# An attention and expert layer on one core: setup loads, masks, step order and expert buffers rearranged

## Chip, cores, metric

One core of a Trainium2 chip. The time is device microseconds of one execution, median of three runs.

## The reference

Three residual sublayers on x (16 sequences of 64 rows, 256 wide), 1024 rows in all:

```
x = x + cross_attention(layernorm(x), ctx, seg)   # latent keys and values, 16 heads,
                                                  # rotary part of 64; key k is seen by a
                                                  # row of segment q only if q-8 <= k <= q
x = x + causal_attention(layernorm(x))            # 16 heads of 16, bias
x = x + experts(layernorm(x))                     # router, top 4 of 64 experts (256-64-256,
                                                  # gated) and 2 shared ones (256-256-256)
```

## The kernel before

Rows are worked on in eight tiles of 128 (two sequences). Each tile passes three stages: x (cross attention), a (self attention) and b/c (router, slots, scatter of rows to experts), skewed by one tile each: a pass of the loop holds stage x of tile t, a of t-1, b of t-2 and c of t-3. The first three passes are written out, the other five are a hardware loop, and two more finish a, b, c. Every engine (TensorE `pe`, VectorE `dve`, ScalarE `act`, GpSimd `pool`) runs its own steps of a pass in one hand-written list, `ORDER` (L79 to L83); the finishing passes have `LAST_ORDER` and `END_ORDER`. A pair such as ("x", 9.5) names a step; an engine that has no function for it skips it. Engines meet at counting semaphores.

Steps of x, with what they do: 1 turn the context on TensorE, x_norm on VectorE; 2 turn the normalised tile; 3 key latents; 4 query latents; 5 turn the latents to rows; 6 rotary keys; 6.5 and 8 rotary queries, halves 0 and 1, which VectorE rotates (`x_rope`) in 7.5 and 8; 7 combined queries; 9 and 9.5 turn the halves of the rotary queries (`x_qt`), which ScalarE copies into QTr (L1069); 8 on ScalarE copies the tile's mask (L1047); 10 and 11 scores of the tile's two sequences (`x_s`, L1303 and L1311, each waits for keys, queries, both halves of QTr and the mask) and `x_soft` (maximum L752, subtraction L755, exponential L1084); 12 and 14 turn the weights; 13 and 15 their products with the latents (L1333) and `x_on`; 16 and 17 turn the results; ("y", 18) combined output projection (L1350). Steps of a: 0 statistics, 0.5 norm, 1 turn, 2 query and key projection (L1366, copied by ScalarE in L1104 and L1108), 3 values (L1121 on ScalarE) and the bias addition on GpSimd (L577), 4 scores, 4.5 maximum, 4.6 subtraction, 4.7 exponential (L1126), 5 turn, 6 products. Steps of b: 1, 2 output; 3 norm; 4 turn; 5 logits; 6, 6.5 choice of experts; 7, 7.5, 9 ranks and slots. c 1 scatters the rows, c 2 the row numbers.

In pass 0 there are setup products as well. `form_uqk` (four products groups, in step x 7 of TensorE) makes combined query weights, copied by VectorE (`keep`, L661). The steps ("s", 0 to 3), `s_uvo`, make combined output weights; the first waits for `ld_late` (nine large loads). VectorE's part of ("s", 1) also takes the statistics of tiles 1 to 7 (L697). VectorE makes the band masks (`band_masks`, L642 to L654) behind the rotary keys of tile 0; SyncE's queue then swaps the mask's two halves (L417). It reaches this only when it has issued its loads, the last of which is the context of tile 1 (L413).

The expert stage follows. The rows of each expert lie in blocks of 64 in device memory, 128 blocks in 16 groups of 8 (NQ); the first 8 groups are the experts' own blocks, the other 8 hold extra blocks whose experts are known only at run time. A group needs its tokens (512 KB, four buffers `x_blk`) and its weights (1.57 MB, WBUF buffers `w_blk`). Results go out by 64 indirect GpSimd scatters (L619) from four buffers `y_blk`. SyncE issues the loads in this order (L477 to L481):

```
for g in range(NQ):
    if g + QBUF < NQ:
        load_tokens(g + QBUF)
    if g + WBUF < NQ:
        load_own(g + WBUF) if g + WBUF < NQ_OWN else load_more(g + WBUF)
```

`load_tokens(g)` waits until group g-4's tokens are turned (L1190), `load_own` and `load_more` until the down products (L1531) of group g-WBUF are done. `load_own` is one issue, `load_more` eight, behind a load of expert numbers into registers. `ld_res` says on which semaphore a final load counts.

## Time and profile before

| | us |
|---|---|
| median of 3 runs | 485.62 (485.35 to 487.57) |
| the profiled execution, its own time | 484.57 |
| its span, first to last instruction | 482.8 |
| TensorE busy | 418.9 (87%) |
| VectorE busy | 291.8 (60%) |
| GpSimd busy | 173.7 (36%) |
| ScalarE busy | 151.3 (31%) |
| mean granted TensorE clock, share of full | 0.944 |

Times in rows are from the span's start. A group of instructions is given with its line in the kernel, its engine, what it writes and reads, and how often. The brackets at a row's end give how long its engine was idle before it and what released it.

### The profile page before, as it was taken

The page shows a single profiled execution, that of the slowest core. Times are in us where ns is not written, and L with a number is a line of the kernel's source. Part 1 is how long each engine was busy: PE and PEld are TensorE (multiplying, and loading weights), DVE is VectorE, ACT ScalarE, POOL GpSimd, SP SyncE. Part 2 cuts the span into 40 slices and gives each one's busy share as a digit, 9 for nine tenths or more (in the row PEclk, how much of TensorE's full clock was granted, in tenths as well). Part 3 has the DMA queues.
Part 4 walks back from the last instruction along what each step waited for, and adds up shares of the span by engine and source line. Part 5 has one row for each costly group of instructions (what it writes and reads, how often), then busy time and mean ns, then how long its engine had stood idle before and what let it go on. Part 6 is the DMA issues. An engine that isn't in the chain of part 4 may idle for free.

```text
span 482.8 us, 11222 instructions
## 1 busy us (share of the span) xinstructions
PE 418.9 (87%) x4287; PEld 350.9 (73%) x4287; DVE 291.8 (60%) x813; ACT 151.3 (31%) x287; POOL 173.7 (36%) x239
## 2 busy tenths in 40 slices
PE   1758999999999999999999998987769978879764
PEld 0535877878788788788887887776558766668653
DVE  0278356359869868678698693565586533435327
ACT  1012235344345254444352452422032311222000
POOL 4001002020262460551633615425603765666720
PEclk9979599999999999999999998989979988889897
DMA  8930794000010100104500137107255999980056
GB/s 262 332 73 2 296 402 155 23 1 3 34 35 1 59 6 22 43 0 138 189 0 22 29 123 262 44 21 284 91 173 195 369 378 377 377 303 16 2 188 247
DMA packets 45794, 67.34 MB, mean 139 GB/s; under 512 B 8521, under 2 KB 40281, under 8 KB 44736
## 3 DMA queue, kind: packets, MB, share of 16 engines
q1 hardware_dynamic: 38560, 57.72, 34.7%
q0 software_dynamic: 5632, 8.43, 5.1%
q10 hardware_dynamic: 1568, 0.73, 0.7%
q8 instruction: 23, 0.38, 0.3%
q14 instruction: 11, 0.09, 0.1%
HBM read 48.70 MB, written 22.07 MB: 147 GB/s over the span
## 4 chain that ended last, share of the span: by engine, by line
PE 51%; DVE 19%; SPq 8%; issue 8%; DMA 6%; POOL 4%; ACT 2%; ACTq 1%; POOLq 0%; DVEq 0%
PE ps L1190 9%; SPq L458 6%; PE ps L1350 6%; PE ps L1311 6%; PE ps L1366 3%; PE ps L1411 3%; PE ps L1285 3%; PE ps L1333 3%; POOL token_results L619 3%; DVE x_max L752 3%; PE ps L1466 2%; PE ps L1273 2%; PE ps L1456 2%; DVE pool_b L755 2%; DMA xpT<-expert_tokens 2%
## 5 line engine op out<-in xcount | busy, mean ns | idle before, releaser
L557 POOL TENSOR_TENSOR rstd<-rstd,half_neg 128x1 f32<-128x1 f32 x8 | 4.5, 560 | 130.6 <-DVE rstd L682 130.6
L752 DVE TENSOR_REDUCE x_max<-ps 128x8 f32<-128x1024 f32 x16 | 19.6, 1224 | 28.1 <-PE ps L1311 28.1
L599 POOL DMA_INDIRECT row_of_slot<-row_now,slot_now x32 | 32.2, 1006 | 8.6 <-issue 8.5
L1456 PE MATMUL ps<-xT,big 128*128 128x256 f32 x128 | 32.5, 412 | 1.7 <-DVE OT L986 1.7
L1333 PEld LDWEIGHTS ps<-kv_nat,xpT 128*128 128x128 f32 x256 | 31.7, 205 | 1.5 <-issue 1.5
L1333 PE MATMUL ps<-kv_nat,xpT 128*128 128x65 f32 x256 | 32.6, 290 | 0.1
L590 POOL DMA_INDIRECT expert_tokens<-rn,slot_now x28 | 29.8, 1064 | 7.9 <-issue 7.9
L1084 ACT ACTIVATE pool_b<-pool_b 128x1024 f32<-128x1024 f32 x16 | 16.9, 1057 | 45.0 <-DVE pool_b L755 45.0
L1456 PEld LDWEIGHTS ps<-xT,big 128*128 128x128 f32 x128 | 26.2, 208 | 5.9 <-issue 1.9
L1350 PE MATMUL ps<-pool_a,OT 128*128 128x256 f32 x128 | 29.5, 384 | 0.0
L1350 PEld LDWEIGHTS ps<-pool_a,OT 128*128 128x128 f32 x128 | 24.0, 193 | 3.2 <-ACT OT L1096 0.2
L1311 PE MATMUL ps<-early,QTn 64*64 64x128 f32 x512 | 26.3, 275 | 0.0
L564 POOL TENSOR_TENSOR pool_c<-pool_d,quarter 128x256 f32<-128x256 f32 x32 | 18.7, 617 | 20.0 <-ACT pool_d L1104 20.0
L1169 ACT COPY rt_b<-ps 128x1024 f32<-128x1024 f32 x16 | 16.2, 1012 | 30.1 <-PE ps L1190 30.1
L1311 PE MATMUL ps<-early,QTr 64*64 64x128 f32 x512 | 25.5, 269 | 0.0
L619 POOL DMA_INDIRECT token_results<-QR,row_u x16 | 15.9, 991 | 22.8 <-DVE QR L986 17.3
L1190 PE MATMUL ps<-ident,pool_b 128*128 128x128 f32 x128 | 17.5, 279 | 4.5 <-ACT pool_b L1084 4.5
L1175 ACT ACTIVATE w_qkvT<-ps 128x256 f32<-128x256 f32 x16 | 6.2, 384 | 44.9 <-PE ps L1517 41.4
L973 DVE TENSOR_TENSOR w_qkvT<-w_qkvT,ps 128x512 f32<-128x512 f32 x16 | 11.0, 687 | 15.1 <-ACT w_qkvT L1175 15.0
L755 DVE TENSOR_TENSOR pool_b<-ps,x_max 128x1024 f32<-128x1024 f32 x16 | 19.6, 1224 | 0.5
L1190 PE MATMUL ps<-ident,ON 128*128 128x128 f32 x96 | 14.9, 304 | 5.6 <-DMA ON<-expert_tokens 4.2
L619 POOL DMA_INDIRECT token_results<-OT,row_u x16 | 15.8, 985 | 10.4 <-DVE OT L986 6.1
(270 smaller groups left out, 1017.1 us busy)
## 6 DMA issues: line engine op xcount, KB each, us to landing
expert_tokens<-big SPq DMA_DIRECT2D x8, 1024.0 KB, 9.4
big<-in_experts_dram SPq DMA_DIRECT2D x3, 1536.0 KB
big<-in_experts_dram SPq DMA_DIRECT2D x24, 192.0 KB
xpT<-expert_tokens SPq DMA_DIRECT2D x8, 512.0 KB
early<-in_ctx_dram SPq DMA_DIRECT2D x8, 256.0 KB, 2.8
...
```

Of the source, the lines that this page charges most:

```text
L458: sp.dma_start(w_blk[k][:, j, :], w_exp[bass.ds(e, 1), :, :].rearrange("o p n -> p (o n)")).then_inc(ld_exp[k], 16)
L564: last = g.tensor_tensor(qbd[:, b, c, :, :], qT[:, c, b * LQ:(b + 1) * LQ].unsqueeze(1).to_broadcast([P, P // SD // 2, LQ]), quarter[:, :] ...
L590: g.indirect_dma_start(out=xs, out_offset=bass.IndirectOffsetOnAxis(ap=slot_now[:, j:j + 1], axis=0), in_=normed(t), in_offset=None).then_ ...
L599: g.indirect_dma_start(out=row_table, out_offset=bass.IndirectOffsetOnAxis(ap=slot_now[:, j:j + 1], axis=0), in_=row_now[:, j:j + 1], in_o ...
L619: g.indirect_dma_start(out=y_rows, out_offset=bass.IndirectOffsetOnAxis(ap=row_u[:, u:u + 1], axis=0), in_=y_blk[k][:, j * D:(j + 1) * D], ...
L752: v.tensor_reduce(x_max[:, b, :], s, AX.X, ALU.max).then_inc(S[f"x_mx{b}"], 1)
L755: v.tensor_tensor(xp[:, b, :, :], s, x_max[:, b, :].unsqueeze(2).to_broadcast([P, HPAIR, LK]), ALU.subtract).then_inc(S[f"x_sub{b}"], 1)
L1190: return m.transpose(dst, src, ident[0:src.shape[0], 0:src.shape[0]])
L1311: last = m.matmul(bank(2 * b + a)[half[r ^ a], h * LK:(h + 1) * LK], query[kind][half[r], 4 * a + h, LQ * b:LQ * b + LQ], key[kind][half[r ...
L1333: last = m.matmul(bank(k)[:, h * w:(h + 1) * w], xpT[:, b, 4 * n + h, :], kv_nat[:, b, :], start=True, stop=True)
L1350: last = m.matmul(bank(4)[:, 0:D], OT[:, k, par, :, :], uvo_sb[:, k, par, :], start=(n == 0), stop=(n == H // 2 - 1))
L1456: last = m.matmul(bank(2 * part + k)[:, 2 * P * n:2 * P * n + 2 * P], w[:, k, c, P * n:P * n + P], xT[:, c, 2 * v:2 * v + 2, :], start=(c ...
```

## The change

- WBUF is 8. The eighth weight buffer is a new array `queries`, of which QTn, QTr and QR are now parts. The token, result and diagonal buffers that lay in these or next to them lie in other arrays (`extra`, `is_all`, `both`, `logit`, `chosen`, `w_outT`). Group 7's weights are loaded behind group 6's, once the last tile's scores are done.
- The key latent weights are loaded once and copied on the chip; rows of w_kvc and w_dq are read as pairs (512 and 768 bytes in one piece instead of 256 and 384), with the turns of context and tile permuted to suit. w_dq, w_qr and the rotary query table go first on SyncE's queue. The semaphores are split so that each step waits for its own loads.
- The band masks are made by GpSimd behind the first tile's reciprocal root; the copies of the combined query weights are made by ScalarE; the zero fill by GpSimd in ("s", 3).
- ORDER is new, and so ("s", 0) stands between ("x", 9) and ("x", 9.5), and ("s", 1) in front of ("x", 10).

The diff without context; declarations of semaphores and MASKS = 5 for 8 are left out.

```diff
--- before.py
+++ after.py
...
-WBUF = 7
+WBUF = 8
...
-ORDER = [("x", 1), ("y", 18), ("a", 0), ("x", 2), ("x", 3), ("c", 1), ("x", 4), ("a", 0.5), ("x", 6), ("x", 7.5),
- ("b", 1), ("x", 6.5), ("x", 5), ("x", 8), ("b", 2), ("a", 1), ("x", 7), ("x", 9), ("x", 9.5), ("b", 3),
- ("a", 2), ("c", 2), ("s", 0), ("a", 3), ("x", 10), ("s", 1), ("b", 4), ("x", 11), ("s", 2), ("x", 12.5),
- ("a", 4), ("a", 4.5), ("x", 12), ("b", 5), ("b", 6), ("s", 3), ("x", 14), ("b", 6.5), ("a", 4.6), ("x", 13),
- ("x", 15), ("b", 7), ("a", 4.7), ("a", 5), ("x", 17), ("b", 7.5), ("b", 9), ("x", 16), ("a", 6)]
+ORDER = [("x", 1), ("y", 18), ("a", 0), ("b", 1), ("x", 2), ("x", 3), ("x", 4), ("a", 0.5), ("c", 1), ("b", 2),
+ ("x", 6), ("x", 7.5), ("x", 5), ("x", 6.5), ("a", 1), ("x", 7), ("x", 8), ("x", 9), ("b", 3), ("a", 2),
+ ("s", 0), ("x", 9.5), ("a", 3), ("s", 1), ("x", 10), ("c", 2), ("x", 11), ("b", 4), ("s", 2), ("a", 4),
+ ("x", 12.5), ("b", 5), ("s", 3), ("a", 4.5), ("b", 6), ("a", 4.6), ("x", 12), ("x", 14), ("b", 6.5),
+ ("x", 13), ("x", 15), ("a", 4.7), ("b", 7), ("a", 5), ("x", 16), ("b", 7.5), ("b", 9), ("x", 17), ("a", 6)]
...
-QR = sb("QR", [P, H, R])
-QTn, QTr = (sb(n, [P, HPAIR, P]) for n in ("QTn", "QTr"))
+queries = sb("queries", [P, WQ])
+QTn, QTr = (queries[:, 1024 * n:1024 * n + 1024].rearrange("p (h q) -> p h q", h=HPAIR) for n in range(2))
+QR = queries[:, 2048:3072].rearrange("p (h r) -> p h r", h=H)
...
-comb = sb("comb", [P, NT, E])
+both = sb("both", [P, 2, NT * E])
+comb, picked = (both[:, n, :].rearrange("p (t e) -> p t e", t=NT) for n in range(2))
-picked = sb("picked", [P, NT, E])
...
-    pool_c[:, :], pool_d[:, 0:WQ], early[:, :])]
+    pool_c[:, :], pool_d[:, 0:WQ], early[:, :], queries[:, :])]
-x_blk = [QTn[:, :, :].rearrange("p a b -> p (a b)"), xpT_flat[:, 0:1024], xpT_flat[:, 1024:2048],
+x_blk = [extra[:, :], xpT_flat[:, 0:1024], xpT_flat[:, 1024:2048],
-diag = [m[:, :, :].rearrange("p t e -> p (t e)").rearrange("p (j n) -> p j n", j=TOPK) for m in (
-    comb, picked, chosen)]
-y_blk = [QR[:, :, :].rearrange("p a b -> p (a b)"), QTr[:, :, :].rearrange("p a b -> p (a b)"), extra[:, :],
+diag = [m[:, :, :].rearrange("p a b -> p (a b)").rearrange("p (j n) -> p j n", j=TOPK) for m in (
+    logit, chosen, w_outT)]
+xT_q = rt_b[:, :, :].rearrange("p h r -> p (h r)")
+is_all = sb("is_all", [P, NT, TOPK, E])
+is_flat = is_all[:, :, :, :].rearrange("p t j e -> p (t j e)")
+y_blk = [is_flat[:, 0:1024], is_flat[:, 1024:2048], both[:, :, :].rearrange("p a b -> p (a b)"),
-xT_q = rt_b[:, :, :].rearrange("p h r -> p (h r)")
-is_all = sb("is_all", [P, NT, TOPK, E])
...
@@ @block.sync
+    sp.dma_start(w_dq_sb[:, :, :], w_dq.rearrange("(p c) n -> p c n", c=DC)).then_inc(ld_w2, 16)
+    sp.dma_start(w_qr_sb[:, :], w_qr).then_inc(ld_w2, 16)
+    sp.dma_start(rope_q_sb[:, :, :], rope_q).then_inc(ld_small, 16)
-    sp.dma_start(w_qr_sb[:, :], w_qr).then_inc(ld_w1, 16)
...
@@ block.sync, loads of the first groups' weights
+    load_own(7)
...
@@ block.gpsimd
+    def band_masks():
+        pool.wait_ge(ld_seg, 16)
+        g.tensor_copy(seg_f[:, :], seg_i[:, :]).then_inc(masks, 1)
+        pool.wait_ge(masks, 1)
+        dist = xp[:, 0, :, :].rearrange("p h k -> p (h k)").rearrange("p (t k) -> p t k", t=NT)
+        dist2 = ON[:, :, :, :].rearrange("p a b c -> p (a b c)").rearrange("p (t k) -> p t k", t=NT)
+        g.tensor_tensor(dist, key_iota[:, :].unsqueeze(1).to_broadcast([P, NT, LK]),
+                        seg_f[:, :].unsqueeze(2).to_broadcast([P, NT, LK]), ALU.subtract).then_inc(masks, 1)
+        pool.wait_ge(masks, 2)
+        g.tensor_scalar(dist2, dist, 0.0, NEG, ALU.is_gt, ALU.mult).then_inc(masks, 1)
+        pool.wait_ge(masks, 3)
+        g.tensor_scalar(dist, dist, float(-LOOKBACK), NEG, ALU.is_lt, ALU.mult).then_inc(masks, 1)
+        pool.wait_ge(masks, 4)
+        g.tensor_tensor(neg_mask[:, :, 0, :], dist, dist2, ALU.add).then_inc(masks, 1)
+    def x_first(t):
+        if isinstance(t, int) and t == 0:
+            x_rstds(0)
+            band_masks()
+    def s_zeros(n):
+        if n == 1:
+            x_rstds(1)
+        if n == 3:
+            pool.wait_ge(su_ev, SETUP)
+            g.memset(zeros, 0.0).then_inc(su_ev, 1)
...
@@ block.gpsimd
-        ("x", 1): lambda t: x_rstds(0) if isinstance(t, int) and t == 0 else None,
-        "s": lambda n: x_rstds(1) if n == 1 else None,
+        ("x", 1): x_first, "s": s_zeros,
...
@@ block.vector
-        dve.wait_ge(ld_w2, 80)
+        dve.wait_ge(ld_kv, 48)
+        v.tensor_copy(w_kvc_sb[:, :, 1, :], w_kvc_sb[:, :, 0, :]).then_inc(key_weights, 1)
-        v.tensor_copy(w_kr2[upper, :, :], twice(w_kr_sb[upper, :])).then_inc(masks, 1)
-        v.tensor_scalar(w_kr2[lower, :, 0:HALF], twice(w_kr_sb[lower, HALF:R]), -1.0, None, ALU.mult).then_inc(masks, 1)
-        v.tensor_copy(w_kr2[lower, :, HALF:R], twice(w_kr_sb[lower, 0:HALF])).then_inc(masks, 1)
-    def band_masks():
-        dve.wait_ge(ld_small, 64)
+        v.tensor_copy(w_kr2[upper, :, :], twice(w_kr_sb[upper, :])).then_inc(key_weights, 1)
+        v.tensor_scalar(w_kr2[lower, :, 0:HALF], twice(w_kr_sb[lower, HALF:R]), -1.0, None, ALU.mult).then_inc(key_weights, 1)
+        v.tensor_copy(w_kr2[lower, :, HALF:R], twice(w_kr_sb[lower, 0:HALF])).then_inc(key_weights, 1)
-        v.tensor_copy(seg_f[:, :], seg_i[:, :]).then_inc(masks, 1)
-        dve.wait_ge(masks, 4)
-        dist = xp[:, 0, :, :].rearrange("p h k -> p (h k)").rearrange("p (t k) -> p t k", t=NT)
-        dist2 = rt_b[:, :, :].rearrange("p h r -> p (h r)").rearrange("p (t k) -> p t k", t=NT)
-        v.tensor_tensor(dist, key_iota[:, :].unsqueeze(1).to_broadcast([P, NT, LK]),
-                        seg_f[:, :].unsqueeze(2).to_broadcast([P, NT, LK]), ALU.subtract).then_inc(masks, 1)
-        dve.wait_ge(masks, 5)
-        v.tensor_scalar(dist2, dist, 0.0, NEG, ALU.is_gt, ALU.mult).then_inc(masks, 1)
-        v.tensor_scalar(dist, dist, float(-LOOKBACK), NEG, ALU.is_lt, ALU.mult).then_inc(masks, 1)
-        dve.wait_ge(masks, 7)
-        v.tensor_tensor(neg_mask[:, :, 0, :], dist, dist2, ALU.add).then_inc(masks, 1)
-        dve.wait_ge(masks, MASKS)
...
@@ block.vector, s_uvo
-            v.memset(zeros, 0.0).then_inc(su_ev, 1)
...
@@ block.vector, x_kr
-            dve.wait_ge(ld_small, 64)
+            dve.wait_ge(ld_small, 48)
-        if isinstance(t, int) and t == 0:
-            for g in range(4):
-                keep(g, form_uqk(g))
-            band_masks()
...
@@ block.scalar, its loads
-            (w_kvc_sb[:, :, 0, :], w_kvc.rearrange("(c p) n -> p c n", p=P), ld_w2),
-            (w_kvc_sb[:, :, 1, :], w_kvc.rearrange("(c p) n -> p c n", p=P), ld_w2),
-            (w_dq_sb[:, :, :], w_dq.rearrange("(c p) n -> p c n", p=P), ld_w2),
-            (w_kr_sb[0:KVC, :], w_kr, ld_w2), (w_kr_sb[KVC:P, :], w_kr, ld_w2),
-            (rope_k_sb[0:R, :, :], rope_k, ld_small), (rope_k_sb[R:P, :, :], rope_k, ld_small),
-            (seg_i[:, :], seg, ld_small), (rope_q_sb[:, :, :], rope_q, ld_small)):
+            (w_kvc_sb[:, :, 0, :], w_kvc.rearrange("(p c) n -> p c n", c=DC), ld_kv),
+            (w_kr_sb[0:KVC, :], w_kr, ld_kv), (w_kr_sb[KVC:P, :], w_kr, ld_kv),
+            (seg_i[:, :], seg, ld_seg), (rope_k_sb[0:R, :, :], rope_k, ld_small),
+            (rope_k_sb[R:P, :, :], rope_k, ld_small)):
...
@@ block.scalar
+        if isinstance(t, int) and t == 0:
+            for g in range(4):
+                _, dst, src = form_uqk(g)
+                act.wait_ge(su_pe, g + 1)
+                s.copy(dst, src).then_inc(su_ev, 1)
...
@@ block.tensor, x_ctxT and x_nT
-                last = tr(bank(0)[:, (c * BT + b) * P:(c * BT + b + 1) * P], ctx_sb[:, b, c * P:(c + 1) * P])
+                last = tr(bank(0)[:, (c * BT + b) * P:(c * BT + b + 1) * P],
+                          ctx_sb[:, b, :].rearrange("p (n c) -> p c n", c=DC)[:, c, :])
-            last = tr(bank(1)[:, c * P:(c + 1) * P], xn[:, c * P:(c + 1) * P])
+            last = tr(bank(1)[:, c * P:(c + 1) * P], xn[:, :].rearrange("p (n c) -> p c n", c=DC)[:, c, :])
-            pe.wait_ge(ld_w2, 80)
-            pe.wait_ge(masks, 3)
+            pe.wait_ge(key_weights, 4)
...
@@ block.tensor, x_qcT
+        if isinstance(t, int) and t == 0:
+            pe.wait_ge(ld_w2, 32)
...
@@ block.tensor, x_q
+            pe.wait_ge(ld_w1, 32)
...
@@ block.tensor, x_qr
-            if isinstance(t, int) and t == 0:
-                pe.wait_ge(ld_w1, 48)
```

## Rows read from the trace of the kernel before

**Rows 1.** Timeline of TensorE, start and second tile: start us, us, what [idle before <-releaser]

```profile
14.09 2.05 PE L1234 MATMUL ps<-early 128*128 128x256 f32 x4 [6.95 <-DVE w_kr L636]
...
35.43 0.60 PE L1303 MATMUL ps<-mask_now,pick 64*128 64x512 bf16 x2
...
47.73 1.09 PE L1190 MATMUL ps<-ident,pool_b 128*128 128x128 f32 x8 [2.35 <-ACT pool_b L1084]
...
48.78 6.35 PE L1333 MATMUL ps<-kv_nat,xpT 128*128 128x65 f32 x32
...
56.27 1.97 PE L1190 MATMUL ps<-ident,ON 128*128 128x128 f32 x8 [1.14 <-DVE ON L768]
...
58.91 4.14 PE L1350 MATMUL ps<-pool_a,OT 128*128 128x256 f32 x16
...
83.42 3.76 PE L1333 MATMUL ps<-kv_nat,xpT 128*128 128x65 f32 x32
```

**Rows 2.** Timeline of VectorE, first tile

```profile
27.08 1.23 DVE L654 TENSOR_TENSOR extra<-pool_b,rt_b 128x1024 bf16<-128x1024 f32 x1
...
38.01 1.23 DVE L752 TENSOR_REDUCE x_max<-ps 128x8 f32<-128x1024 f32 x1 [1.77 <-PE ps L1311]
...
40.41 2.37 DVE L697 BATCH_NORM_STATS2 x_stats<-x_sb 128x6 f32<-128x256 f32 x7
...
44.11 1.22 DVE L752 TENSOR_REDUCE x_max<-ps 128x8 f32<-128x1024 f32 x1
```

**Rows 3.** Stretches: us, busy (x count) of PE, PEld, DVE, ACT, POOL; PEclk, DMA share, GB/s

```profile
48.00:59.00 11.00, 9.86 (x53) 9.29 (x51) 4.21 (x11) 2.78 (x6) 0.00 (x0) 0.57 0.68 277
...
190.00:222.80 32.80, 32.26 (x349) 27.61 (x349) 25.36 (x83) 14.46 (x30) 13.13 (x18) 1.00 0.08 25
...
378.00:430.00 52.00, 42.48 (x610) 35.76 (x608) 21.16 (x27) 11.56 (x17) 33.08 (x35) 0.90 1.06 373
```

**Rows 4.** Timeline of TensorE, one steady tile

```profile
201.92 1.95 PE L1366 MATMUL ps<-pool_d,w_qkvT 128*128 128x128 f32 x16
...
204.67 0.39 PE L1303 MATMUL ps<-mask_now,pick 64*128 64x512 bf16 x2
...
213.33 1.09 PE L1190 MATMUL ps<-ident,pool_b 128*128 128x128 f32 x8 [0.23 <-ACT pool_b L1084]
...
218.44 1.09 PE L1190 MATMUL ps<-ident,pool_c 128*128 128x128 f32 x8 [0.25 <-ACT pool_c L1126]
```

**Rows 5.** Loads of a group's tokens (source L439): what TensorE idled for, us, times

```profile
  PE ps L1190: 10.2, 7
```

**Rows 6.** Timeline of TensorE, expert groups 12 to 14

```profile
430.69 1.23 PE L1190 MATMUL ps<-ident,xpT 128*128 128x128 f32 x8 [1.77 <-DMA xpT<-expert_tokens]
...
431.84 1.98 PE L1531 MATMUL ps<-pool_c,w_qkvT 64*64 64x128 f32 x32
...
438.06 1.10 PE L1531 MATMUL ps<-pool_d,w_qkvT 64*64 64x128 f32 x32
```

**Rows 7.** Stretch behind the first loads, columns as in rows 3

```profile
25.00:27.00 2.00, 1.24 (x12) 1.05 (x10) 1.97 (x3) 0.00 (x0) 0.00 (x0) 1.00 0.55 159
```

**Rows 8.** GpSimd's bias addition (source L577): duration ns min/median/max

```profile
L577 POOL TENSOR_TENSOR x_sb<-x_sb,bout_sb x8: 724/734/743, 76.1 to 302.0; 128x256 f32 x5, 128x256 f32<-128x256 f32 x3
```

**Rows 9.** Timeline of SyncE's queue, start

```profile
21.62 0.43 SPq L413 DMA_DIRECT2D early<-in_ctx_dram  x1
...
28.34 1.39 SPq L417 DMA_DIRECT2D extra<-extra  x2
```

**Rows 10.** Timeline of ScalarE, start

```profile
31.93 0.41 ACT L1047 COPY mask_now<-extra 128x256 bf16<-128x256 bf16 x1 [11.69 <-DMA extra<-extra]
```

**Rows 11.** Timeline of ScalarE, one steady tile

```profile
202.15 1.08 ACT L1069 COPY QTr<-ps 128x512 f32<-128x512 f32 x2
...
203.99 0.62 ACT L1104 ACTIVATE pool_d<-ps,bqk_sb 128x128 f32<-128x128 f32 x2 [0.76 <-PE ps L1366]
...
205.00 0.75 ACT L1121 COPY pool_d<-ps 64x256 f32<-64x256 f32 x2
```

8 lines of the change are left out of this document (4 added, 4 removed).

## The prediction

> **What bounds the kernel now.** I read the page, then the stretches, the chain of waits, and each engine's timeline. Three regimes follow each other. (1) *The start*, up to the first combined projection at 58.91 [rows 1]: TensorE waits. It stands until 14.09 for the small key weights. Then it follows VectorE, which builds the masks, rotates the queries, and puts statistics of seven tiles (2.37) and a setup copy between its two softmax parts (38.01 and 44.11) [rows 2]. The transposes of the second part start at 47.73 after 2.35 us idle; the granted clock from 48 to 59 is 0.57 [rows 3], and 32 products take 6.35 instead of the next tile's 3.76 [rows 1]. (2) *The steady tiles*, 32.8 us each: TensorE is busy 32.26 of 32.80 at clock 1.00 [rows 3]; its only stalls are 0.23 and 0.25 [rows 4]. An order can win little there. (3) *The sixteen expert groups*: from 378 to 430 the DMA share is 1.06 at 373 GB/s [rows 3], and TensorE waits 10.2 us in seven pieces for tokens [rows 5]. The last piece ends at 430.69 [rows 6]; from there the chain of waits runs over GpSimd's scatters. The rest (the last two tiles' routing, the final sums) is not touched.
>
> **The start, step by step.** *Small loads.* Key weights are read once instead of twice, in rows twice as long, and w_dq moves to SP's queue; VectorE gets one more small copy. Key products can then start as soon as the first tile is normalised and copied, at some 8 us, and at worst stay at 14.09. The value hardly matters, for two later gates hold: the late loads (setup step 0 now stands between the two turns of the rotary queries, so TensorE stops there until they have landed), and the swapped mask. All loads share one path that is busy until about 26 (share 0.55 between 25 and 27) [rows 7]. Behind the late ones only three small loads stand, so I put their landing at 24.5.
> *Masks to GpSimd.* VectorE loses a cast, two two-input operations of 1.23 [rows 2] and two one-input ones. GpSimd takes 0.734 for 128x256 [rows 8], so 2.9 for 128x1024 as upper bound, and VectorE's 1.23 as lower: four take 5 to 12 us. Begun at 7 to 13, with the segment ids, they end between 12 and 25; I take 19, near the upper price but with ids at 7.5. SP issues its last load at 21.62 [rows 9], so it reaches the swap at 22.1 and the masks are hidden under its queue; above that, each late microsecond counts. GpSimd's next power is due behind 30.
> *The rule against this step:* GPSIMD Engine Reference of the Trainium skill, section 4.1 Engine selection, gives elementwise work to VectorE, as two-input operations are about twice slower on GPSIMD. By it the two operations of 1.23 cost 2.5 each, the masks still end before 22, and the sum stays; the row's 2.9 against 1.23 is somewhat worse.
> *Swap and mask.* From the swap's issue at 28.34 to the mask's copy at 31.93 are 3.6 us [rows 9, 10]. Issued at 22.1 it lands at 25.7 with nothing before it, at 29.7 if it starts only when the path is dry; I take 27.3, as little is queued by then. Three ScalarE copies behind it (0.41, and 1.08 for two [rows 10, 11]) put the first scores at 28.8. The copies of the combined query weights, now on ScalarE, are long done; they cost less than VectorE's and lie in TensorE's shadow.
> *Softmax.* VectorE's first maximum starts 2.6 after the scores (35.43 to 38.01 [rows 1, 2]): 31.4, if statistics and setup copies are behind it. These start when step 0's products can be copied (27.2) and take 3.6 (from 40.4 to 44.1 [rows 2]): done at 30.8. From the first maximum to the second transposes were 9.7 us, of which 3.6 are these statistics and a copy; they no longer stand between, so 6.1: 37.5 instead of 47.73, **-10.2**. TensorE fills its wait with setup steps 2 and 3 and has no gap of 2.35, so I expect the upper clock level (1.00, 2.4 GHz) and 3.76 for 6.35: **-2.6**. The first half is turned before the second now, so behind the last division stand one turn and one copy instead of two: 1.5 of the 2.64 between 56.27 and 58.91 [rows 1]: **-1.1**. Start: -13.9. Bounds: -8.9 (swap at 29.7, low clock, hence 2.4 and 2.6 less) and -14.5. GpSimd's zero fill lies beside TensorE's products; if it were late, only SP's zero writes would be, which nothing reads before the first scatter two tiles on.
>
> **The steady tiles.** TensorE does the same work in another order. The attention's subtraction now stands before the choice of experts on VectorE, so its exponential is ready earlier and the 0.25 goes; the router's transposes stand behind the second scores, so the 0.23 falls to 0.1. But the second half of the turned rotary queries is copied on ScalarE behind the four query and key copies, and all heads' scores wait for it. Those start 2.07 after the projection's start (201.92 to 203.99), the next in line starts at 205.00, and the half takes 0.54: 3.6 [rows 4, 11]. TensorE has projection and values (201.92 to 204.67, 2.75) and four transposes (half of 1.09) to do: 3.3 [rows 1, 4]. With a release's few hundredths it stalls 0.4 to 0.5. Net 0.5 + 0.1 - 0.48 = **+0.1 a tile, +0.7 for seven**. Bounds: -0.45 a tile with no new stall, +0.6 if the later second rotation adds to it: -3 to +4. On GpSimd the token scatter keeps its place, and the row scatter now waits behind the bias addition (0.734), needed only a tile later. Group 7's weights go behind group 6's in front of the last tile's end, 1.57 MB in an almost idle stretch: nothing.
>
> **The expert groups.** One would expect one load less in the saturated stretch, 1.57 MB / 373 GB/s = 4.2 us [rows 3]. Not so throughout. SP issues the tokens of group g+4 and then the weights of group g+7, now g+8. Before, the weights of 7, 8, 9, ... stand ahead of the tokens of 5, 6, 7; now those of 8, 9, 10. Up to the tokens of 12 as many bytes stand ahead as before; only those of 13 to 15 have one load less. And group 7's weights were one issue, group 8's are eight behind a register load, so the first of these tokens are issued later. The waits up to group 12 stay. The one before 430.69 (1.77) goes, and the down products behind it take 1.10, as at 438.06, instead of 1.98 [rows 6]: -2.6 on TensorE. GpSimd, which from there works without a break, ends as much earlier: **-2.6**. Bounds: 0 (token 12 late through SP's longer train) and -4.2.
>
> **Sum.** 484.57 (span 482.8 and 1.8 around it) - 13.9 + 0.7 - 2.6 = 468.8. The median of the runs is 1.05 higher, 485.62: I predict **469.8**.
>
> **Rivals.** (a) *A late gate at the start.* Late loads, masks at their upper price or a swap behind a full path come 2 to 5 us later, and the clock stays low: the start gives 6 to 9 instead of 13.9: 474 to 478. For it: everything passes one full path. Against: SP has issued all by 22. Chance 0.2. (b) *The eighth buffer frees the token queue after all*: all 10.2 us of waits go [rows 5], 7.6 more than forecast: 462. Against: the order of the queue and the share of 1.06. Chance 0.08. A smaller form (-4.2 there, no new stall in the tiles) gives 464 to 466, 0.15. (c) *Slower.* The second turned copy holds the scores of every tile. At its worst TensorE stands from the values' end through half and projection copies, 2.2 us in each of seven tiles, and such gaps bring the low clock, as the 2.35 did (0.57, 6.35 for 3.76), another 2 to 3: 15 and 20 on 469.8 give up to 505, 491 with half of the clock's part. It decides from 2.6 us a tile on; the rows allow 0.5. Chance 0.04. (d) *The start stays as it is*, since landing alone rules it: 484. Against: masks and statistics leave VectorE's path for certain. 0.03. The forecast has 0.5.
>
> **Numbers.** The range takes the forecast with its bounds, the smaller form of (b), and (a): 463 to 478; (b) in full, (c) and (d) are outside. A measurement of this kernel tells 0.5% (2.4 us) from no change. Faster by more 0.93, within 0.03, slower 0.04.
>
> **What would show it.** Key products at about 8 instead of 14.09; TensorE idle before setup step 0 until 24 to 25; the mask's copy near 27; the first combined projection near 45, at a clock near 1.00. In each tile a stall of some 0.5 before the scores and none before the attention's transposes. In the groups, waits for tokens up to 12 as before and none from 13. It is wrong if the mask's copy comes after 30, if a tile takes over 33.5, or if the token waits vanish altogether.

## The result, and the profile after

The changed kernel takes 469.16 us (median of 4 runs, 465.44 to 470.23); on the same chip the kernel before takes 485.49 us. The ratio is 0.9645, interval 0.9581 to 0.971. In a later batch of five rounds the same kernel took 472.16 us (468.36 to 472.66), ratio 0.9686, interval 0.9649 to 0.9722. Both lie in the forecast's range of 463 to 478, 0.6 below and 2.4 above its 469.8. Ratios, unlike medians, are taken over runs in the faster of the chip's two states, and the only profile below that is of a run in the slower one is that of "old order, copies first".

The profiled execution of after took 470.23 us, its span is 468.5, 14.3 less than before. Five marks cut both spans into the same pieces:

| piece | before | after | difference | forecast |
|---|---|---|---|---|
| start, to the first combined projection | 58.91 | 45.13 | -13.78 | -13.9 |
| seven tiles, first to eighth combined projection | 229.18 | 226.43 | -2.75 | +0.7 |
| middle, to the first expert group's turn | 64.59 | 68.35 | +3.76 | 0 |
| groups, first turn to last scatter | 108.65 | 107.81 | -0.84 | -2.6 |
| end | 21.47 | 20.78 | -0.69 | 0 |

The start is right by itself. The total is right because the errors of the rest nearly cancel (-3.4, +3.8, +1.8, -0.7): the profiled execution gained 1.5 less than forecast. That the first batch's median comes to 0.6 of the forecast is luck as well. The forecast added 1.05 for a median above the profiled execution, as before the change, and here the median lies 1.07 below it.

TensorE's timeline at the start of the changed kernel answers to [rows 1]:

```profile
7.96 2.05 PE L1247 MATMUL ps<-early 128*128 128x256 f32 x4 [0.82 <-DVE w_kr L667]
...
14.14 5.27 PE L1207 MATMUL ps<-big 128*96 128x64 f32 x32
19.87 3.78 PE L1289 MATMUL ps<-qcT,pool_a 96*128 96x128 f32 x16 [0.46 <-ACT pool_a L1074]
...
24.70 0.60 PE L1203 MATMUL ps<-ident,queries 128*128 128x128 f32 x4
25.31 1.09 PE L1207 MATMUL ps<-big 128*64 128x256 f32 x8
...
29.42 0.39 PE L1317 MATMUL ps<-mask_now,pick 64*128 64x512 bf16 x2 [0.71 <-ACT queries L1082]
29.74 1.98 PE L1325 MATMUL ps<-early,queries 64*64 64x128 f32 x64
...
36.78 2.13 PE L1203 MATMUL ps<-ident,pool_b 128*128 128x128 f32 x16
38.86 3.76 PE L1347 MATMUL ps<-kv_nat,xpT 128*128 128x65 f32 x32
...
45.13 3.69 PE L1364 MATMUL ps<-pool_a,OT 128*128 128x256 f32 x16 [0.24 <-issue]
```

Key products start at 7.96 instead of 14.09. Setup step 0 (25.31) shows no wait: TensorE reached it late by itself, behind products that took 5.27 and 3.78. Those are the lengths of the lower clock level, though the profile's clock column has 1.00 from 14 to 24: in "old order, copies first" the same two groups take 5.28 and 3.78 at a granted clock of 0.50, in "masks on VectorE" 2.85 and 2.05 at 1.00. The 32 products of weights and latents take 3.76, not 6.35.

VectorE's softmax, answering to [rows 2]: the statistics (27.50) stand ahead of the first maximum, and the two maxima are 2.4 us apart instead of 6.1.

```profile
27.50 2.37 DVE L711 BATCH_NORM_STATS2 x_stats<-x_sb 128x6 f32<-128x256 f32 x7
...
31.79 1.23 DVE L762 TENSOR_REDUCE x_max<-ps 128x8 f32<-128x1024 f32 x1 [0.51 <-PE ps L1325]
...
34.19 1.22 DVE L762 TENSOR_REDUCE x_max<-ps 128x8 f32<-128x1024 f32 x1
```

GpSimd's masks, SyncE's swap and ScalarE's copy of the mask, three timelines that answer to [rows 8 to 10]:

```profile
10.43 0.19 POOL L561 CAST seg_f<-seg_i 128x8 f32<-128x8 int32 x1 [4.50 <-DMA seg_i<-in_seg_dram]
10.70 1.90 POOL L565 TENSOR_TENSOR pool_b<-key_iota,seg_f 128x1024 f32<-128x1024 f32 x1
12.69 3.67 POOL L568 TENSOR_SCALAR ON<-pool_b 128x1024 f32<-128x1024 f32 x1
16.44 3.64 POOL L570 TENSOR_SCALAR pool_b<-pool_b 128x1024 f32<-128x1024 f32 x1
20.16 2.35 POOL L572 TENSOR_TENSOR extra<-pool_b,ON 128x1024 bf16<-128x1024 f32 x1
```

```profile
20.43 0.43 SPq L416 DMA_DIRECT2D early<-in_ctx_dram  x1
22.55 1.39 SPq L420 DMA_DIRECT2D extra<-extra  x2
```

```profile
27.70 0.41 ACT L1055 COPY mask_now<-extra 128x256 bf16<-128x256 bf16 x1 [3.00 <-DMA extra<-extra]
```

The masks end at 22.5, behind SyncE's last load (20.43), so for 1.7 us it is GpSimd that holds the swap. The mask is copied at 27.70 instead of 31.93.

Stretches of after, as in [rows 3]: the one behind the first tile, then most of the groups, then one steady tile. In the second the groups stand some 12 us further on than in [rows 3], so its DMA share and rate can't be set against those of before.

```profile
48.00:59.00 11.00, 10.84 (x72) 8.62 (x70) 6.76 (x18) 5.10 (x14) 1.41 (x3) 1.00 1.02 396
...
378.00:430.00 52.00, 39.99 (x649) 34.29 (x650) 20.77 (x25) 12.44 (x18) 32.27 (x34) 1.00 0.83 289
175.30:207.90 32.60, 32.04 (x350) 27.77 (x349) 25.66 (x83) 14.43 (x30) 12.78 (x18) 1.00 0.08 24
```

A steady tile on TensorE's timeline, as in [rows 4]; the only stall left stands ahead of the scores:

```profile
185.53 1.95 PE L1380 MATMUL ps<-pool_d,w_qkvT 128*128 128x128 f32 x16
187.43 0.66 PE L1203 MATMUL ps<-ident,queries 128*128 128x128 f32 x4
187.92 1.03 PE L1387 MATMUL ps<-w_qkvT,pool_d 128*128 128x256 f32 x4
189.47 0.39 PE L1317 MATMUL ps<-mask_now,pick 64*128 64x512 bf16 x2 [0.52 <-ACT queries L1082]
```

Who waited for the loads of tokens in after, as in [rows 5]: more than before, not less.

```profile
  PE ps L1203: 14.8, 7
```

TensorE's timeline at the expert groups 12 and 13 of after, as in [rows 6]: the wait before group 12 is there (2.32), that before 13 has gone, and the down products take 1.10.

```profile
413.73 1.23 PE L1203 MATMUL ps<-ident,extra 128*128 128x128 f32 x8 [2.32 <-DMA extra<-expert_tokens]
...
418.40 1.23 PE L1203 MATMUL ps<-ident,xpT 128*128 128x128 f32 x8
419.56 1.10 PE L1545 MATMUL ps<-pool_b,w_qkvT 64*64 64x128 f32 x32
```

### The profile page after: what moved, and what is told of

It reads as the page before. It is cut to its first block, busy times and chain, and to the rows that moved or that the text cites. A ratio compares the mean times of both kernels' runs of the same rounds, so it can differ in the third digit from the quotient of the medians.

```text
span 468.5 us, 11221 instructions
## 1 busy us (share of the span) xinstructions
PE 410.8 (88%) x4287; PEld 348.4 (74%) x4287; DVE 286.5 (61%) x804; ACT 152.4 (33%) x291; POOL 185.3 (40%) x245
## 4 chain that ended last, share of the span: by engine, by line
PE 54%; issue 11%; SPq 9%; POOL 9%; DMA 8%; DVE 5%; ACT 3%; ACTq 1%; POOLq 0%; DVEq 0%
PE ps L1203 10%; SPq L461 6%; PE ps L1347 6%; PE ps L1325 5%; PE ps L1364 5%; PE ps L1425 3%; POOL token_results L649 3%; PE ps L1299 3%; PE ps L1289 3%; PE ps L1480 3%; PE ps L1403 2%; PE ps L1470 2%; PE ps L1380 2%; DMA extra<-expert_tokens 2%; DMA is_all<-token_results 2%
## 5 line engine op out<-in xcount | busy, mean ns | idle before, releaser
L649 POOL DMA_INDIRECT token_results<-is_all,row_u x32 | 31.6, 988 | 32.5 <-DVE is_all L996 24.5
L1470 PE MATMUL ps<-xT,big 128*128 128x256 f32 x128 | 34.3, 430 | 1.7 <-DVE OT L996 1.7
L630 POOL DMA_INDIRECT row_of_slot<-row_now,slot_now x32 | 32.1, 1004 | 8.6 <-issue 8.5
L1325 PE MATMUL ps<-early,queries 64*64 64x128 f32 x1024 | 31.6, 273 | 0.0
L621 POOL DMA_INDIRECT expert_tokens<-rn,slot_now x28 | 28.2, 1007 | 7.9 <-issue 7.9
L1325 PEld LDWEIGHTS ps<-early,queries 64*64 64x64 f32 x1024 | 27.8, 133 | 3.6 <-issue 3.6
L1347 PEld LDWEIGHTS ps<-kv_nat,xpT 128*128 128x128 f32 x256 | 29.2, 192 | 1.5 <-issue 1.5
L1347 PE MATMUL ps<-kv_nat,xpT 128*128 128x65 f32 x256 | 30.1, 276 | 0.1
L996 DVE COPY is_all<-ps 128x1024 f32<-128x1024 f32 x8 | 9.8, 1225 | 17.4 <-PE ps L1545 17.4
L983 DVE TENSOR_TENSOR w_qkvT<-w_qkvT,ps 128x512 f32<-128x512 f32 x16 | 11.0, 688 | 14.4 <-ACT w_qkvT L1188 14.3
L750 DVE TENSOR_TENSOR queries<-ps,rope_q_sb 128x512 f32<-128x512 f32 x16 | 11.1, 692 | 14.0 <-PE ps L1299 13.9
L649 POOL DMA_INDIRECT token_results<-both,row_u x16 | 15.8, 985 | 8.6 <-DVE both L996 4.4
```

Source lines behind the costliest of these rows:

```text
L621: g.indirect_dma_start(out=xs, out_offset=bass.IndirectOffsetOnAxis(ap=slot_now[:, j:j + 1], axis=0), in_=normed(t), in_offset=None).then_ ...
L630: g.indirect_dma_start(out=row_table, out_offset=bass.IndirectOffsetOnAxis(ap=slot_now[:, j:j + 1], axis=0), in_=row_now[:, j:j + 1], in_o ...
L649: g.indirect_dma_start(out=y_rows, out_offset=bass.IndirectOffsetOnAxis(ap=row_u[:, u:u + 1], axis=0), in_=y_blk[k][:, j * D:(j + 1) * D], ...
L1325: last = m.matmul(bank(2 * b + a)[half[r ^ a], h * LK:(h + 1) * LK], query[kind][half[r], 4 * a + h, LQ * b:LQ * b + LQ], key[kind][half[r ...
L1347: last = m.matmul(bank(k)[:, h * w:(h + 1) * w], xpT[:, b, 4 * n + h, :], kv_nat[:, b, :], start=True, stop=True)
L1470: last = m.matmul(bank(2 * part + k)[:, 2 * P * n:2 * P * n + 2 * P], w[:, k, c, P * n:P * n + P], xT[:, c, 2 * v:2 * v + 2, :], start=(c ...
```

## The experiments

Every kernel is the changed one with the edit shown. "Before" took 487.32, 486.29 and 486.19 us in the three batches; ratios are to it. y0 is the first combined projection's start, a tile the time between two of them in the hardware loop, the middle the piece of that name in the first table, scatters the time from the start of the first to that of the last of the 64. The changed kernel itself moved by 3 us between two batches, so smaller differences of medians between batches say nothing; there the marks in the traces decide.

| kernel | median | ratio, interval | mask copy | y0 | tile | middle | scatters |
|---|---|---|---|---|---|---|---|
| changed | 469.16 | 0.9645, 0.9581 to 0.971 | 27.70 | 45.13 | 32.6 | 68.35 | 91.69 |
| changed, again | 472.16 | 0.9686, 0.9649 to 0.9722 | 27.65 | 44.99 | 32.6 | 68.40 | 92.70 |
| old loads | 473.12 | 0.9732, 0.9655 to 0.9808 | 32.15 | 50.24 | 32.5 | 66.39 | 90.91 |
| masks on VectorE | 470.01 | 0.9649, 0.9566 to 0.9731 | 28.26 | 46.66 | 32.6 | 68.74 | 91.21 |
| old order | 486.77 | 0.9981, 0.9939 to 1.0023 | 27.91 | 61.11 | 33.0 | 64.61 | 91.92 |
| old order, copies first | 482.44 | 0.9925, 0.9886 to 0.9963 | 27.87 | 55.70 | 33.0 | 68.79 | 91.68 |
| statistics between | 475.83 | 0.9825, 0.9776 to 0.9874 | 27.34 | 50.04 | 32.6 | 68.34 | 91.33 |
| turned half first | 466.20 | 0.959, 0.9537 to 0.9643 | 28.13 | 45.47 | 32.1 | 68.78 | 91.34 |
| seven buffers | 471.34 | 0.9711, 0.963 to 0.9792 | 28.21 | 46.38 | 32.6 | 64.55 | 91.72 |
| seven buffers, again | 471.18 | 0.968, 0.9638 to 0.9723 | 27.74 | 45.11 | 32.6 | 68.79 | 91.81 |
| tokens two ahead | 461.18 | 0.9513, 0.9479 to 0.9548 | 28.05 | 45.55 | 32.6 | 66.09 | 83.45 |
| best | 458.90 | 0.9433, 0.9389 to 0.9477 | 27.64 | 45.19 | 32.1 | 65.97 | 85.21 |
| best, seven buffers | 460.51 | 0.9445, 0.9403 to 0.9487 | 28.15 | 45.49 | 32.1 | 67.20 | 85.51 |

### The start

**Old loads.** The key latent weights twice, in rows of 256 bytes, w_dq and the rotary query table back on ScalarE's queue, the segment ids behind the rotary key tables, the two turns unpermuted.

```diff
...
-(w_kvc_sb[:, :, 0, :], w_kvc.rearrange("(p c) n -> p c n", c=DC), ld_kv),
+(w_kvc_sb[:, :, 0, :], w_kvc.rearrange("(c p) n -> p c n", p=P), ld_kv),
+(w_kvc_sb[:, :, 1, :], w_kvc.rearrange("(c p) n -> p c n", p=P), ld_kv),
+(w_dq_sb[:, :, :], w_dq.rearrange("(c p) n -> p c n", p=P), ld_w2),
...
```

> The changed kernel with the setup loads of before (short rows, key weights twice, w_dq and the rotary query table last on ScalarE's queue). Theory: key products start at 14 instead of 8 and TensorE reaches setup step 0 at 30 instead of 25.3, since it runs the chain of the first tile behind them; first combined projection 4 to 6 us later, 49 to 51, time 472 to 476. Rival (the late loads and the mask at 25 to 28 gate everything): projection at 45 to 46.5, time 467 to 471.

Key products start at 13.62, TensorE reaches setup step 0 at 30.95 and y0 is 50.24, all as the theory had it. So the loads are worth 5.1 us of the start; the median (473.12) alone would not show it. What comes last is TensorE's own chain behind the key products. Its timeline from the second turn of the rotary queries to the first scores has no wait for the mask:

```profile
32.75 0.66 PE L1202 MATMUL ps<-ident,queries 128*128 128x128 f32 x4 [0.71 <-DVE queries L754]
33.34 1.09 PE L1206 MATMUL ps<-big 128*64 128x256 f32 x8
34.36 0.39 PE L1316 MATMUL ps<-mask_now,pick 64*128 64x512 bf16 x2
```

The mask is close behind as a cause. The segment ids land at 15.1, GpSimd's masks end at 27.2 and the swap is issued then; the copy comes at 32.15. The scores started 1.7 us behind it in the changed kernel, so with early key products they would still have waited until about 33.9 (an estimate; no run has that combination).

**Masks on VectorE.**

```diff
+ def x_kr(t): ...
+     if isinstance(t, int) and t == 0:
+         band_masks()
- def x_first(t): x_rstds(0); band_masks()
+ def x_first(t): x_rstds(0)
```

> The changed kernel with the band masks on VectorE again, behind the rotary keys. Theory: VectorE idles 8.4 us there in the new order (16.5 to 24.9), so its 4 us of masks cost nothing: the mask's copy stays at 27 to 28, the first projection at 45 to 46, time 467 to 471. Rival (taking the masks off VectorE is part of the win): projection 3 to 4 us later, at 48 to 49, time 471 to 475.

The time is in the theory's range; the mask's copy (28.26) and y0 (46.66) are just above theirs, and the rival's 48 to 49 is not reached. The two medians, 470.01 and 469.16, can't be told apart. y0 moves by 1.5 us, but that can't be put down to the masks. TensorE's early products run at the upper clock level here, it waits 4.20 us for the late loads, and step 0 follows at the lower level. The same is seen with the masks on GpSimd, in the first profile with seven buffers, whose y0 is 46.38:

```profile
14.36 2.86 PE L1206 MATMUL ps<-big 128*96 128x64 f32 x32
...
25.80 1.98 PE L1206 MATMUL ps<-big 128*64 128x256 f32 x8 [4.77 <-DMA x_sb<-in_x_dram]
```

VectorE is idle for 8.44 us before the rotation in the changed kernel, so it has room for the masks. Nor does GpSimd's hold on the swap cost anything that this trace shows: with the masks done early SyncE issues the swap at 21.07, not 22.55, and the mask is still copied at 28.26, not 27.70. The masks' move to GpSimd is worth little or nothing.

**Old order.**

```diff
-ORDER = [("x", 1), ("y", 18), ("a", 0), ("b", 1), ("x", 2), ...
+ORDER = [("x", 1), ("y", 18), ("a", 0), ("x", 2), ("x", 3), ...   # the one of before
```

> The changed kernel with the step order of before. Theory (the start is won by the order as much as by the loads): the mask is still swapped by 27 to 28 and the first scores start near 29, but statistics and a setup copy stand between the two softmax parts again, so the second transposes come near 41 instead of 36.9 and the first combined projection at 50 to 53, against 45.13 with the new order and 58.91 before. The tiles go back from 32.6 to 32.9 us each. Time 474 to 478. Rival (the loads and the engines' shares alone win it): projection at 45 to 46 and time 467 to 471.

Both were wrong: the whole gain goes, 0.9981. TensorE's timeline has a gap that no theory had:

```profile
28.64 1.54 PE L1207 MATMUL ps<-big 128*96 128x64 f32 x8 [11.50 <-ACT pool_a L1074]
```

and ScalarE's timeline of the same kernel tells why:

```profile
27.91 0.40 ACT L1055 COPY mask_now<-extra 128x256 bf16<-128x256 bf16 x1 [14.00 <-DMA extra<-extra]
28.22 0.90 ACT L1074 COPY pool_a<-ps 96x256 f32<-96x256 f32 x3
```

In the old order step ("x", 8), the mask's copy, stands ahead of ("x", 7), which now holds ScalarE's copies of the combined query weights. They wait 14 us for a mask that they don't need, and TensorE waits for them. The move of the copies to ScalarE only works if they stand ahead of the mask's copy.

**Old order, copies first.** The same, with the four copies ahead of the mask's wait.

```diff
 def x_mask(t):
+    if isinstance(t, int) and t == 0:
+        for g in range(4): ...   # the copies of L1074
     if isinstance(t, int) and t == 0:
         act.wait_ge(masks, MASKS)
```

> The changed kernel with the old step order, but ScalarE copies the combined query weights of the first tile ahead of the mask, not behind it. Theory (the run with the old order lost its gain because those copies stood behind the mask on ScalarE; with that out of the way what is left of the new order's gain at the start is the statistics and copies between the softmax parts, 3.6 us, one turn, 1.1 us, and the low clock, 2 to 3 us): TensorE forms its products without the idle 11.5 us, the mask's copy stays near 27.9, the first combined projection comes at 51 to 53, tiles keep the old 33.0 us, and the median is 478 to 481. Rival (the old order is slow by itself, the blocked copies hardly matter): first projection still at 58 or later, median 484 to 487. Second rival (the order brought nothing but the unblocked copies): first projection near 46, median 473 to 475.

TensorE's gap goes: the longest idle time inside `form_uqk` and before the query products is 0.46 instead of 11.50. The ratio falls from 0.9981 to 0.9925, some 3 us, with intervals that overlap a little; the median of 482.44 and y0 at 55.70 are above the theory's 478 to 481 and 51 to 53. So the new order is worth far more than the unblocked copies. The profiled execution (486.56) is 4 us above the median, so y0 is an upper figure. From the first maximum to the products of weights and latents it takes 10.8 (34.10 to 44.87) where the changed kernel takes 7.1: the 3.7 us of statistics and copies. Those products take 7.06 and not 3.76; this row is TensorE's, at the lower clock level:

```profile
44.87 7.06 PE L1347 MATMUL ps<-kv_nat,xpT 128*128 128x65 f32 x32
```

**Statistics between.** The new order, with only the setup steps put back.

```diff
-("s", 0), ("x", 9.5), ("a", 3), ("s", 1), ("x", 10), ("c", 2),
+("x", 9.5), ("a", 3), ("s", 0), ("x", 10), ("s", 1), ("c", 2),
```

> The changed kernel with the new order, but setup step 0 put behind both turns of the rotary queries and step 1, with the statistics of tiles 1 to 7, between the scores of the two sequences, as before the change. Theory (the statistics cost their own 3.6 us on VectorE's softmax path, and TensorE's gap there brings a lower clock): the first combined projection at 49 to 51 instead of 45.1, all else as in the changed kernel, median 473 to 475. Rival (TensorE is the bound at the start of the changed kernel, as it goes cold through its setup products, so that statistics between the parts are hidden): first projection within 1 us of 45.1, median 468 to 470.

y0 comes at 50.04, inside the theory's 49 to 51, the median 0.8 above its end; the rival has fallen. Four rows of TensorE's timeline (setup step 0, the first scores, the transposes of the second part, the products behind them):

```profile
24.64 1.98 PE L1207 MATMUL ps<-big 128*64 128x256 f32 x8 [0.81 <-DMA x_sb<-in_x_dram]
...
29.51 3.42 PE L1325 MATMUL ps<-early,queries 64*64 64x128 f32 x64
...
42.72 1.09 PE L1203 MATMUL ps<-ident,pool_b 128*128 128x128 f32 x8 [1.47 <-ACT pool_b L1097]
43.77 3.76 PE L1347 MATMUL ps<-kv_nat,xpT 128*128 128x65 f32 x32
```

The +4.9 us are 1.2 of a first maximum that comes later (33.00 for 31.79) and 3.7 between it and the products (10.77 for 7.07). The 3.7 are the statistics and a copy. The 1.2 are the clock's: the first 64 score products take 3.42 instead of 1.98 (granted clock 0.53 from 22 to 33), though they start as early as in the changed kernel. Behind the gap the clock costs nothing: 3.76, although TensorE idled 1.14 and 1.47 us shortly before. So of the theory's two parts the statistics came as it had them, and the lower clock came elsewhere. The first row also shows when the late loads had landed here: 24.6.

### The tiles

**Turned half first.** ScalarE copies the query and key projection in ("a", 3), behind the second turned half, not in ("a", 2).

```diff
...
-("a", 2): a_qk, ("a", 3): a_v,
+("a", 3): lambda t: (a_qk(t), a_v(t)),
...
```

> The changed kernel, but ScalarE copies the query and key projection behind the second turned half of the rotary queries instead of ahead of it. Theory (the stall of 0.52 us before every tile's scores is that copy alone): the stall goes in the hardware loop's tiles, a tile takes 32.1 instead of 32.6, and the median is 465 to 467, 3 to 4 us less than the changed kernel's. Rival (the query and key copies then come late themselves, and the stall moves to the self attention's scores or its bank): tiles stay within 0.1 us of 32.6 and the median stays at 468.5 to 470.5.

The stall is gone, a tile takes 32.09 us, the seven 222.93 instead of 226.43, the median is 466.2: stall, tile and median as the theory had them. The stretch of one tile now has TensorE busy for all but 0.05 us:

```profile
175.98:208.07 32.09, 32.04 (x350) 27.76 (x349) 25.54 (x82) 14.43 (x30) 12.75 (x18) 1.00 0.10 30
```

### The expert groups

**Seven buffers, twice.**

```diff
-WBUF = 8
+WBUF = 7
...
-            load_own(7)
...
```

> The changed kernel with seven weight buffers, group 7's weights loaded behind the first group's down products. Theory (the same bytes stand ahead of the tokens up to group 12): token waits at turns 6 to 12 remain and one more appears at turn 13; from the first scatter to the end of the last one 93 to 95 us, against 92.7 with eight and 94.0 before; time 468 to 473, 1 to 3 above the changed kernel's. Rival (the buffer frees the queue by 4 us): 96 to 97 for that stretch and 472 to 476.

> The changed kernel with seven expert buffers once more, beside the unchanged one, five rounds. Theory (the eighth buffer is worth only the wait of the token load of group 13 or less, as the queue's order keeps the waits up to group 12): 0 to 2.6 us slower than the changed kernel of this batch, scatters 91.5 to 93 us. Rival (it frees the queue in part): 3 to 4.5 us slower. Second rival (with the longer issue train of group 8's weights it costs what it brings): within 0.5 us.

**The changed kernel again**, in the same batch as the second of these:

> The changed kernel once more, unchanged, to see how far it moves by itself and to have it beside the next three on one chip. Theory (the 3.8 us more between the last tile's combined projection and the first expert group, 68.4 against 64.6, is not the change's: TensorE's clock drops there at another moment, and three of the seven kernels with the change's parts had 64.6 to 66.4): start 45 to 46, tiles 32.6, scatters 91 to 92 us, the middle anywhere from 64.5 to 69, median 467.5 to 470.5, runs apart by 4 us or more. Rival (the middle is fixed by the eighth buffer's load or the new order): middle at 68.3 +- 0.3 again, and runs within 1.5 us.

472.16 with eight buffers, 471.18 with seven: no difference within an error of 0.4% on each ratio, so neither the theory's 0 to 2.6 nor the second rival's 0 can be singled out, but the first rival's 3 and more is out. The changed kernel's median is above the 467.5 to 470.5 expected. Of the first expectation's token waits the one at turn 13 was missing (415.50 starts at once); in the second profile it is there with 0.63. Scatters take 91.69 and 92.70 with eight, 91.72 and 91.81 with seven. The unchanged kernel alone decides nothing about the middle: it came at 68.40, as the rival had it, but the runs lie 4.3 us apart, as the theory had it. The two profiles with seven buffers decide it (below).

**Tokens two ahead.** SyncE issues the tokens of group g+6 ahead of the weights of group g+8.

```diff
+for g in range(2):
+    load_tokens(g + QBUF)
 for g in range(NQ):
-    if g + QBUF < NQ:
-        load_tokens(g + QBUF)
+    if g + QBUF + 2 < NQ:
+        load_tokens(g + QBUF + 2)
```

> The changed kernel, but SyncE issues the tokens of group g+6 (not g+4) ahead of the weights of group g+8. Theory (TensorE waits for tokens in groups 6 to 12 because three loads of weights, not needed for over 15 us, stand ahead of them in the queue, and the eighth buffer did not change that): the token waits, 14.8 us in seven pieces, fall under 4 us, GpSimd's 64 scatters then set the pace at 82 to 86 us from first to last instead of 91.7, and the median is 459 to 464. Rival (the stretch is bound by the bytes moved, at a DMA share above 1, so waits only move from tokens to weights): scatters still take 90 to 92 us, waits before the up products appear instead, median 468 to 471.

461.18 and 83.45 us for the scatters, as the theory had it; only the token waits fell less, to 7.0 us in four. They are late ones (turns 11 to 14) and mostly hidden behind GpSimd's work. The first 30 us behind the first scatter, in the changed kernel and then in this one, are the case in two rows:

```profile
356.03:386.03 30.00, 23.91 (x388) 20.36 (x384) 15.61 (x27) 7.36 (x11) 21.20 (x22) 1.00 1.03 357
```

```profile
354.17:384.17 30.00, 30.00 (x488) 25.91 (x488) 18.13 (x30) 9.14 (x14) 22.99 (x24) 1.00 1.03 358
```

The DMA share and the rate are the same, 1.03 and some 357 GB/s. TensorE goes from 23.91 to 30.00 busy because what arrives is what it needs next. GpSimd scatters one in 1.29 us; 63 of these are 81.3 of the 83.45. Of the two breaks one (1.3 us, the second row) waits for results, and one (0.7 us, one scatter later) for nothing that the profile shows:

```profile
394.29 0.99 POOL L651 DMA_INDIRECT token_results<-OT,row_u  x1 [0.30 <-issue]
...
417.51 0.98 POOL L651 DMA_INDIRECT token_results<-is_all,row_u  x1 [1.57 <-DVE is_all L998]
```

### Both together

**Best** has the edits of "turned half first" and "tokens two ahead"; **best, seven buffers** has WBUF = 7 as well.

> Both improvements together: the tokens two groups ahead of the weights in SyncE's queue, and ScalarE's query and key copies behind the second turned half. Theory (one is in the tiles, the other in the groups; they add): tiles 32.1, scatters 83 to 84 us from first to last, median 456 to 459. Rival (what the tiles gain is lost where the clock drops behind them): 460 to 462.

> The same with seven expert buffers. Theory (once the tokens are ahead, GpSimd's scatters set the pace and the weights have more than 10 us to spare, so the eighth buffer is worth nothing): scatters 83 to 85 us, within 1 us of the kernel with eight. Rival (with seven buffers the weights are held back until the down products of their buffer, and the token load ahead of them waits for a later turn, so they come late): waits before the up products, scatters 86 us or more, 3 to 6 us slower than with eight.

458.9 us, at the upper end of the theory's 456 to 459, ratio 0.9433: faster than before by 5.7% and than the changed kernel of its batch by 13 us. The tiles' 3.4 us are there; the scatters took 85.21, not the 83 to 84 expected and 1.8 us longer than in "tokens two ahead", by a longer break behind the 48th (3.0 for 1.3). With seven buffers 460.51: the intervals overlap widely. Its scatters take 85.51, also just beyond the expected 85, with breaks in other places (1.26, 0.66 and 1.51 us behind the 40th, 44th and 48th). The rival's 3 us or more are not there.

## Why the prediction was right, and where it was not

**The start: right, term by term.** Three pieces, before and after: to the first maximum 38.01 and 31.79 (-6.2, forecast -6.6); from there to the products of weights and latents 10.77 and 7.07 (-3.7, forecast -3.6); from there to the projection 10.13 and 6.27 (-3.9, forecast -3.7 for clock and turn together). The mask's copy was forecast at 27.3 and came at 27.70. Some details behind this were off and cancelled or had room:

- The segment ids came at 10.4, not 7.5, and the masks cost 11.8 us, at the top of the 5 to 12. Inside this sum the compares were beyond their bound: 3.67 and 3.64, where 2.9 was the upper bound from [rows 8]; VectorE takes 0.69 for each. So the masks ended at 22.5 and not 19, and the swap was issued 0.45 us later than forecast. By the Trainium skill (GPSIMD Engine Reference, section 4.1 Engine selection) two-input operations are about twice slower on GPSIMD. The trace agrees roughly: 1.90 and 2.35 against VectorE's 1.23, so 1.5 and 1.9 times.
- The swap's landing was a value chosen between 25.7 and 29.7. In the twelve profiles of the changed kernel and its variants other than "old loads" the copy came between 27.34 and 28.26, and the one swap that was issued 1.5 us earlier ("masks on VectorE") landed no earlier. The loads ahead of it seem to set it, which is argued, not shown.
- TensorE was to wait for the late loads until 24 to 25. In the changed kernel no such wait is seen, as its products at the lower clock level (5.27 and 3.78) fill the time. Where they run at the upper level the wait is there: 4.8 to 5.5 us in three kernels whose start is the changed kernel's ("tokens two ahead", "best", "best, seven buffers") and in the first profile with seven buffers, with step 0 at 25.24 to 25.80. So the gate is real and some 0.7 to 1.3 us later than the 24.5 forecast, and the lower level ahead of it costs little: y0 is 44.99 to 45.47 with it (four profiles) and 45.19 to 46.38 without (four).
- The start of the key products was said to hardly matter. At 13.62, in "old loads", it does: TensorE's chain behind them then reaches the first scores at 34.36, 4.9 us later and behind the mask.
- The clock's 2.6 us were tied to the gap of 2.35. "Statistics between" leaves gaps of 1.14 and 1.47 there and keeps 3.76; the gap of 2.35 in "old order" goes with 6.93, that of 2.11 in "old order, copies first" with 7.06. Consistent with the forecast; that the gap's length decides is argued from these rows, not shown.

What the parts are worth apart: loads 5.1 us, the setup steps' place 3.7 and 1.2 more by the clock in the one profile taken, masks on GpSimd nothing that can be told from the clock. They overlap, and without the new order the ScalarE copies cost all of it.

**The tiles: the step that failed is "TensorE does the same work in another order".** The stalls came as forecast: 0.25 and 0.23 gone, 0.52 new (forecast 0.4 to 0.5), so they are even. But a tile takes 32.60, where before has 32.90. The step priced the same work at the same time. The same instructions take less room beside other neighbours: from start to start the query latents (L1257) take 0.44 instead of 0.63, the ranks' two products 0.05 instead of 0.47 with the stall of 0.25 inside, the rotary key product (L1267) 0.53 instead of 0.63, the turn of the latents (L1275) 0.27 instead of 0.37, a rotary query product (L1299) 0.86 instead of 0.96. Others lose some of it (the projection L1380 takes 1.90 for 1.78). "Old order" has a tile of 32.98 and each of these at its length of before, so it is the order. That is 0.3 us a tile in the loop, and 0.9 and 0.4 in the first and the last of the seven (31.57 and 32.09 for 32.51 and 32.47): the -2.75. The lower bound of -0.45 a tile held it, but as a stall that stays away, which was not the cause.

**The middle: a term that the sum didn't have.** +3.8 us in two profiles of the changed kernel. TensorE's clock falls there at one moment or another. With seven buffers the same kernel was profiled with 64.55 and, on another chip, with 68.79. TensorE's timeline behind the last combined projection, first of the one and then of the other, after the same three gaps:

```profile
279.08 0.44 PE L1202 MATMUL ps<-ident,pool_d 128*128 128x128 f32 x2 [0.89 <-DVE pool_d L701]
279.98 3.62 PE L1379 MATMUL ps<-pool_d,w_qkvT 128*128 128x128 f32 x16 [0.46 <-ACT pool_d L1126]
```

```profile
277.89 0.44 PE L1202 MATMUL ps<-ident,pool_d 128*128 128x128 f32 x2 [0.89 <-DVE pool_d L701]
278.79 2.05 PE L1379 MATMUL ps<-pool_d,w_qkvT 128*128 128x128 f32 x16 [0.46 <-ACT pool_d L1126]
```

The stretch 20 to 30 us behind that projection, first of the one and then of the other:

```profile
292.70:302.70 10.00, 9.16 (x62) 7.80 (x60) 7.36 (x24) 5.55 (x7) 0.18 (x1) 1.00 0.01 2
```

```profile
291.50:301.50 10.00, 10.00 (x57) 8.78 (x55) 6.89 (x22) 4.62 (x6) 0.00 (x0) 0.76 0.01 2
```

In the first the clock is low early (3.62 for 2.05, the level of 1.2 GHz for that of 2.4), where TensorE has idle time to lose, and 1.00 in the stretch in which it has most to do. In the second it is the other way round: TensorE is busy all 10 us at 0.76. The same program gives both, so the 3.8 us are not shown to be the change's. Why 7 of the 14 profiles have 68.3 to 68.8 and both extremes appear under both numbers of buffers stays open. It may be one reason why runs of one kernel lie 4 us apart.

**The groups: the size was off, and the eighth buffer has no measurable part in it.** Relative to the first scatter, the turns of groups 7 to 12 stand at 22.2 to 55.9 before and at 24.0 to 57.7 after: 6.74 us a group in both, the queue's pace, and all 1.8 us later, as the forecast's bound of 0 (the longer train of issues) had it. That is the eighth buffer's: turn 7 stands at 23.9 to 25.2 in six further kernels with eight buffers and the old place of the token loads, and at 22.2 and 21.9 with seven. The first tokens behind a weight load are issued 3.5 us behind the first scatter (359.49, behind eight issues), with seven buffers 1.6 us ahead of it (351.27, behind one). From group 12's turn to the last scatter it is 37.1 before and 34.0 after: -3.1, the forecast's -2.6. The sum is -1.3, and -0.3 in the second profile; the piece in the table shows -0.84, as the first scatter comes 0.5 later behind the first turn. The failed step is that the wait before group 13 goes because one load fewer stands ahead of it: with seven buffers it goes too, or shrinks to 0.63, as the one before group 12 grows (2.63 and 2.17 for 0.70). The two together are 2.5 before, 2.3 after, 2.6 and 2.8 with seven. The reason given for the waits up to 12, the order of SyncE's queue, was right: "tokens two ahead" takes them away with the same bytes at the same rate. Rival (b), in which the buffer alone frees the queue, is refuted, though what it promised (462) is there for two lines of order.

**The rivals.** (a), a late gate at the start, is what "old loads" does: 473.12, just below its 474. (c), the second turned copy as a bound, had its mechanism in the trace with 0.52 us a tile, far from the 2.6 at which it decides. Its 491 is a slip: 469.8, 15 and half of 20 are 495. (d) didn't come.
